# Maximum-pass tile ahead of the transposed score tile in TensorE's program

### What is the reference?

```python
rel_idx = jnp.clip(pos[None, :] - pos[:, None], -MAX_REL, MAX_REL) + MAX_REL
rel_k = rel_k_emb[rel_idx]
rel_v = rel_v_emb[rel_idx]
scores = jnp.einsum('bihd,bjhd->bhij', Q, K) * inv_sqrt_dk
scores = scores + jnp.einsum('bihd,ijd->bhij', Q, rel_k) * inv_sqrt_dk
attn = jax.nn.softmax(scores, axis=-1)
ctx = jnp.einsum('bhij,bjhd->bihd', attn, V)
ctx = ctx + jnp.einsum('bhij,ijd->bihd', attn, rel_v)
```

### What does the change do?

TensorE's loop over the tiles issues `score_rows(t)` first and `score_cols(t)` second. The waits go with them: the wait for `m_in` stands behind the first maximum tile of a step instead of ahead of the loop, and the waits for the exponential of tile t-3 (or for the banks of the relative values, at tiles 1 and 2) stand behind the wait for a maximum bank. The programs of the other engines are the same.

```diff
                 banks = max_banks(tables)
-                pe.wait_ge(m_in, 32)
-                pe.sem_inc(m_in, -32)
                 for t in range(NT):
-                    if t >= 3:
-                        pe.wait_ge(exp_ok, t - 2)
-                    elif t >= 1:
-                        pe.wait_ge(relv_free, t)
-                    score_cols(t, b4, b3)
                     if left >= 1:
                         if t == 0 and i % UNIT == UNIT - 1:
                             pe.wait_ge(dt_ok, DF)
                             pe.sem_inc(dt_ok, -DF)
                         if t >= len(banks):
                             pe.wait_ge(s_free, t - len(banks) + 1)
                         score_rows(t, n4, n3, banks)
+                    if t == 0:
+                        pe.wait_ge(m_in, 32)
+                        pe.sem_inc(m_in, -32)
+                    elif t >= 3:
+                        pe.wait_ge(exp_ok, t - 2)
+                    else:
+                        pe.wait_ge(relv_free, t)
+                    score_cols(t, b4, b3)
```

### Where does the old version spend its time?

How to read it: one execution, slowest core, us unless ns; L and a number is a source line. 1 busy time by engine, 2 the same in 40 slices (tenths; PEclk the granted TensorE clock), 3 DMA queues, 4 the chain that set the end, 5 groups by cost and what they waited for, 6 DMA issues and landing times. The chain is left out here.

```text
span 6312.6 us, 164034 instructions
## 1 busy us (share of the span) xinstructions
PE 5825.6 (92%) x67980; PEld 3195.9 (51%) x67980; DVE 4298.5 (68%) x9391; ACT 3310.2 (52%) x5811; POOL 1270.5 (20%) x1297
## 2 busy tenths in 40 slices
PE   5887999999999999999999999999999999578987
PEld 2444455555455555555555555555555555355554
DVE  4765766676676766666776767766676677278885
ACT  2553555565565666555665655655565565222221
POOL 2443111111111111111111111111111111033343
PEclk8997999999999999999999999999999999899998
DMA  3445122222222222222222222222222221234443
GB/s 119 176 175 145 19 38 41 42 40 36 37 36 38 36 36 36 37 41 40 40 40 37 36 38 36 36 40 42 39 40 36 36 38 21 67 111 124 137 137 93
DMA packets 283112, 377.95 MB, mean 60 GB/s; under 512 B 131102, under 2 KB 218368, under 8 KB 269572
## 3 DMA queue, kind: packets, MB, share of 16 engines
q1 hardware_dynamic: 270084, 342.40, 25.1%
q0 software_dynamic: 12288, 25.21, 1.6%
HBM read 244.04 MB, written 129.62 MB: 59 GB/s over the span
## 5 line engine op out<-in xcount | busy, mean ns | idle before, releaser
L1145 DVE TENSOR_REDUCE tmax<-pp 128x1 f32<-128x512 f32 x4096 | 2748.6, 685 | 624.5 <-PE pp L928 586.8
L1110 ACT ACTIVATE prob<-pp 128x512 f32<-128x512 f32 x4096 | 2373.1, 598 | 1096.8 <-DVE pp L1182 685.1
L942 PE MATMUL pp<-qpk,kpk 98*128 98x512 bf16 (+5 forms) x6656 | 1647.8, 310 | 46.1 <-ACT prob L1110 22.3
L928 PE MATMUL pp<-kpk,qpk 96*128 96x512 bf16 (+7 forms) x5632 | 1588.9, 327 | 6.0 <-PEq L908 1.4
L1182 DVE TENSOR_TENSOR pp<-pp,dt 128x160 f32<-128x160 f32 (+2 forms) x2560 | 796.4, 312 | 675.0 <-PE pp L942 659.6
L1226 POOL COPY dt<-prob 128x768 f32<-128x768 f32 (+2 forms) x640 | 434.5, 679 | 4030.3 <-PE pp L953 4030.3
L953 PE MATMUL pp<-prob,vs 128*17 128x512 f32 (+3 forms) x11264 | 1081.2, 484 | 0.2 <-PEq L1047 0.2
L942 PEld LDWEIGHTS pp<-qpk,kpk 98*128 98x128 bf16 (+1 forms) x6656 | 552.5, 100 | 863.3 <-ACT prob L1110 577.0
L928 PE MATMUL pp<-identb,dt 128*32 128x32 bf16 (+1 forms) x5632 | 803.9, 202 | 4.1 <-issue 4.1
L928 PEld LDWEIGHTS pp<-identb,dt 128*32 128x32 bf16 (+1 forms) x5632 | 445.8, 95 | 693.7 <-issue 554.5
L928 PEld LDWEIGHTS pp<-kpk,qpk 96*128 96x128 bf16 (+1 forms) x5632 | 550.1, 100 | 267.8 <-DVE tmax L1145 62.0
(11 more groups left out here) (143 smaller groups left out, 4786.8 us busy)
## 6 DMA issues: line engine op xcount, KB each, us to landing
qpk<-q_parts SPq DMA_DIRECT2D x384, 128.0 KB
kpk<-k_parts SPq DMA_DIRECT2D x384, 128.0 KB, 7.2
xin<-in_L_attn_x_dram SPq DMA_DIRECT2D x32, 1024.0 KB, 5.7
rb<-recip_by_head SPq DMA_DIRECT2D x256, 128.0 KB, 2.7
q_parts<-part SPq DMA_DIRECT2D x96, 256.0 KB, 2.2
k_parts<-part SPq DMA_DIRECT2D x96, 256.0 KB, 2.3
v_by_block<-vout SPq DMA_DIRECT2D x128, 128.0 KB, 1.7
rb<-v_by_block SPq DMA_DIRECT2D x64, 256.0 KB, 7.2
```

Source lines behind the costliest of these rows:

```text
L928: mm = pe.matmul(o, l, r, start=(n == 0), stop=(n == len(mms) - 1), skip_group_check=True)
L942: mm = pe.matmul(to, kpk[0:rows, b3, at:at + P], queries(qpk[0:rows, b4], h, lo, hi), start=(n == 0), stop=True, skip_group_check=True)
L1110: act.activation(prob[:, q % RING * HB + t % HB], bank(ST_BANKS[t % 3]), ACT.Exp, scale=SCALE).then_inc(exp_ok, 1)
L1145: v.tensor_reduce(tmax[:, t // NC, t % NC:t % NC + 1], bank(banks[t % len(banks)]), AX, ALU.max).then_inc(s_free, 1)
```

### How long did it take before?

| | |
|---|---|
| time, median of 3 runs | 6292.54 us (6285.91 to 6294.28) |
| profiled execution: its time, its span | 6314.37 us, 6312.6 us |
| granted TensorE clock, mean | 0.961 |
| PE busy (matmul) | 5825.6 us, 92% |
| DVE (VectorE) busy | 4298.5 us, 68% |
| ACT (ScalarE) busy | 3310.2 us, 52% |
| POOL busy | 1270.5 us, 20% |
| DMA | 377.95 MB, 60 GB/s |

### What did the forecast say?

The prediction took TensorE as nearly gapless in the tile loop, with VectorE close behind. It summed 6293 + 71 (two-bank waits) - 18 (exponential waits) - 1 (waits for the maxima) = 6345 us, range 6280 to 6395.

### Did it help?

Slower: a run takes 4.1% more time than it did.

| | before | changed |
|---|---|---|
| time, median of 4 runs each | 6293.14 us | 6557.23 us (6546.64 to 6558.15) |
| ratio | | 1.0414, 95% interval 1.0397 to 1.0430 |
| span of the profiled execution | 6312.6 us | 6556.3 us |
| granted clock | 0.961 | 0.964 |
| PE / DVE / ACT busy | 5825.6 / 4298.5 / 3310.2 us | 6049.5 / 4262.4 / 3335.1 us |

The kernel became 264 us slower, 4.1 us for each of the 64 groups. The instructions and bytes are the same, and the granted clock nearly so. PE's busy time grew by 224 us though it does the same matmuls: their ends are modelled, so a delay of 0.1 to 0.2 us behind a matmul is counted as busy. That alone says that most of the loss isn't in the waits that the profile lists for PE.

A forecast was written before the change was run, and what follows sets the result against it.

The forecast's parts named there:

- Order alone was taken as free, and TensorE's work as unchanged: Tile loop: TensorE needs 0.67 us a pair; the forecast sum adds only waits between engines, nothing for the order itself.
- the three-bank steps cost nothing in the forecast: Steps whose maximum tiles have three banks: "With three banks I expect nothing.".
- TensorE waits for a maximum behind the add: Two-bank steps, quads 0, 2, half of 3: waits of about 0.6 and 0.25 us; 2.3 us a group, 31 groups, 71 us.
- A filled wait for the exponential: Plain quad behind the join: the maximum tile now ahead fills a 0.29 us wait, one a group, 63 groups, saving 18 us.
- The wait for the maxima's DMA behind the first maximum tile: Three idle stretches of TensorE, 15.7 us in all: a maximum tile of about 0.4 us fills each, saving 1 to 2 us.
- The rival named: Two-bank waits vanish in slack of VectorE-bound stretches, only filled exponential waits remain: 6274 us; chance of faster 0.12.

### Why was the prediction wrong?

The main cause of the measured loss is that the new order doubles TensorE's changes of output width around the values. In the old order the values (17 output partitions a matmul) came directly behind the narrow identity matmul (32) that ends a maximum tile; in the new order a full-width score tile stands between them. That costs 0.21 to 0.23 us in each of 12 quads of a step, about 140 to 170 us of the 264 us lost. Exchanging the two tiles there alone, in one tile of four, made the kernel before 2.83% slower (178 us, of which 23 us are new waits of TensorE for maxima), out of a whole loss of 4.14% (264 us). Putting the old order back in that one tile of the changed kernel gave 2.29% (144 us) back. With the order of the change kept, but the narrow identity matmuls ahead of the values made full width, the loss fell from 4.14% to 2.14%, while the same widening without the reordering cost 0.18%: 2.18% or 137 us for the width. So it is the width and its sequence, and neither the shortness of the matmul nor the lateness of the score tile. The width of the weights and that of the output are one number here, and no run separates them.

The Trainium skill, page "TensorEngine Tiling (Array Packing)", section Key Properties, has the rule: "Changing tiling mode (not just tile) drains the TensorE". The trace is in keeping with such a stop of about 0.1 us at each change, if full and narrow width count as two modes here. It is as much in keeping with another reading of its own rows: behind a full-width matmul the load of narrow weights (0.09 us) starts only together with its own matmul, and that of full-width weights 0.22 us ahead. No run separates the two.

Point by point:

- *Order alone was taken as free, and TensorE's work as unchanged.* This step failed, and it was decisive. The sum held only waits between engines, and kept TensorE's time for a pair of tiles as it was. It missed the 140 to 170 us of the width changes, which no wait of the matmuls shows: they are counted in the busy matmul time (5825.6 to 6049.5 us). The same step made the three-bank steps cost nothing in the forecast; with the new order in these steps alone the kernel took 80 us more.
- *Where two banks hold the maximum tiles, TensorE waits for a maximum behind the add, 2.3 us a step, 71 us.* The direction was right. The waits are in the trace of the changed kernel (0.31 and 0.24 us idle at the start of quad 2, both ended by the maximum). The new order in two-bank steps alone cost 6.0 us a step, of which 2.5 to 2.8 are width changes; the remaining 3.3 to 3.5 us, 100 to 110 us in all, are 1.4 to 1.5 times the forecast. The place was missed too: the forecast had nearly all of it in quads 0, 2 and 3, with the table matmuls filling the later waits, but in the median two-bank step quads 2 and 3 went from 6.93 to 8.39 us, only 1.0 us more than the width changes explain, and quads 4 to 13 from 43.85 to 47.32 us, 1.9 us more. That these are all bank waits was read from the traces, and no run isolates it: turning VectorE's order to match removed the waits for maxima (38.8 to 0.7 us on TensorE) but made waits for the table bank (39.8 us), at a nearly unchanged 6559 us (ratio 1.0396).
- *A filled wait for the exponential gives back 18 us.* That wait left the list of TensorE's waits, but no run isolates a gain from it, and none shows: the plain quad 5 takes 0.23 us more in a three-bank step, like its neighbours with windows, and the 2.5 us that such a step lost as a whole are what the width changes cost. The size was too large from the start, as the row it came from held 34 such waits, 10.9 us, in about 56 groups, and not 0.29 us in every group.
- *The wait for the maxima's DMA behind the first maximum tile gives 1 to 2 us.* It gave none that can be seen: TensorE's idle time at the start of a step was 15.7 us in three places before and 17.5 us in four after, ended now by the wait for the next group's keys.
- *The range reached 6395 us.* It allowed for a larger bank wait, not for a cost of another kind; the kernel took 6557 us. The rival named, that the bank waits are absorbed and 6274 us remain, did not happen: the waits are in the trace, and larger than forecast.

What stays open: the three measures of the width changes, 137 us (widening), 144 us (old order put back) and about 155 us (178 less the 23 us of waits), lie below the 174 us that 0.23 us in each of 63 x 12 quads would make. With the old order put back in the tile ahead of the values alone, the weight loads waited longer for maxima (653.5 against 516.3 us in the same 4,350 us), which fits such a difference, but it wasn't isolated.

### What carries over to other kernels?

Before reordering TensorE's matmuls, write down the output width of each and count how often it changes from narrow (here 32 and 17) to full (128) and back: neighbours of one width belong together, and here each change costs about 0.1 us that no row of the matmuls' waits shows. The weight loads' rows do show it: their idle time of no named cause ahead of the values went from 134.8 us in 522 places to 246.4 us in 990 (900 to 5250 us). If busy matmul time grows while the matmuls are the same, compare the starts of successive matmuls at one place in both traces. An experiment that makes the engines' orders match again can move a wait onto another buffer, so look at the trace and not at the time alone.

### What did the runs show of the hardware?

A full-width 512-column matmul is followed by the next full-width one after 0.22 to 0.24 us, and by a narrow one after 0.31 to 0.33 us; a full-width one follows a 32-column narrow one after 0.12 us, but a wide one with the same 32 columns after 0.03 us. These distances hardly vary: in the kernel before, from 900 to 5100 us, the median of 448 steps from a full 512-column matmul of a maximum tile to a narrow one is 0.309 us, and of 447 to a full one 0.218 us. A narrow identity matmul (32 wide, bfloat16) and the narrow values behind it (17 wide, float32) start together in the trace, so the change of type doesn't cost this. A contraction over 128 partitions behind one over 101 isn't the cause either: with 128 wide weights the identity follows after 0.22 us. Behind a full-width 512-column matmul, the load of the next full-width weights starts beside that matmul, 0.22 us ahead of its own; the load of narrow ones starts only together with its own matmul. All this was at the full granted clock in the stretches shown (1.00, 2.4 GHz).
